# Unread products in TensorE's waits, and when the expert weights and the rotation tables are loaded

## The chip, the cores and the metric

The kernel runs on all 8 cores of one Trainium2 chip (two dies, cores 0 to 3 and 4 to 7). Each core has five engines that work side by side and meet at semaphores: TensorE (PE, matrix products; PEld is its weight load), VectorE (DVE), ScalarE (ACT), GpSimd (POOL) and SyncE (SP, which here only issues DMAs). Results of PE land in PSUM, eight banks of 2 KB per partition. PE's clock has two levels, 1.2 and 2.4 GHz; the profile gives the share of full speed that was granted, so 0.50 is the lower level. The metric is the device time of the slowest core in microseconds. Before the change three runs took 689.01 (median), 687.56 and 697.8.

## The reference, cut to what matters

The model has two layers on 2048 tokens of width 128.

```python
xn = layernorm(x)                                    # layer 0
x = x + causal_attention_16_heads(xn) + bitlinear_ffn(xn)   # hidden 512, relu squared
xn = layernorm(x)                                    # layer 1
x = x + linear_attention(xn) @ Wo + h + moe(rmsnorm(h))
#   linear_attention: q, k rotated, then relu; sum over all keys of k (v,1)^T; divided by its last column
#   h = xn + rope_causal_attention(rmsnorm(xn)) @ wo   (blocks of 256 tokens are not apart: all 2048 keys, causal)
#   moe: softmax router over 8 experts, the best 2 of them, each silu(h wg) * (h wu) @ wd, hidden 384
```

Softmax takes the maximum of a row away before exp. All arithmetic is f32 in the reference.

## The kernel before, in words

Every core computes layer 0 in full, for all 2048 tokens, since every core needs all keys and values of layer 1. In layer 1 a core has queries only for 256 tokens of its own, and the experts run on these. No data goes between cores.

**Attention** (`attention`, used by both layers) is cut into jobs: layer 0 has 16, namely four chunks of 512 queries (in the order 3, 2, 1, 0, so the longest come first) times four groups of four heads. Layer 1 has four jobs, one for each head group. A job has two halves. In the first, its *maxima*: PE makes queries-by-keys products into one of two slots of PSUM (two banks each, L799, with a product for the hidden keys at L809 where the causal edge passes), and DVE takes the maximum of every row (L996). The maxima are turned (L815) and stored as rows beside the queries (SP, L772), so that the second half needs no subtraction. In the second half come the *scores*, keys by queries, into a ring of three banks (L857); ACT takes exp of them (L928), POOL clears what is hidden (L960), and the *product* of these with the values is summed in bank 7 (L879). ACT then *moves* the sum out (L949, event "move"), PE turns it (*norm*, L820), DVE divides (L1025), PE turns back (*flip*, L825) and after all four head groups multiplies with wo (*proj*). In layer 0 the FFN's products (*network*, up at L890, down at L896) share the ring of three banks.

The two slots of maxima and the ring of scores are the only places where PE waits for DVE and ACT. The order on each engine is written by a planner (`Plan`), a model with fixed costs for every operation (0.10 us for a change between products that use half of PE's rows and products that use all of them, for instance); it emits one list of events, "unit" (one of the maxima, turns, norms, flips, projections, FFN preparations), "scores", "product", "network", "move", and every engine walks through that list. It isn't touched by the change. Scores use half of PE's rows (their tiles begin 50x128, against 128x128 of the others).

**Stages.** Up to 35 us x is loaded, normalised, multiplied with the weights, split into three bf16 parts and staged through memory into the layout of the attention. From 35.3 to 93.3 us there are only maxima (of the first jobs) with FFN products between them. From 93.3 on scores of a job run beside the maxima of later ones. From the flip of the third query chunk at 436.3 us no maxima are left: only scores, products and the last FFN products. Layer 0 ends at 484 us. Then `layer1_front` loads its tables (L1216 on SP's queue: rotation tables of 2 MB, own tables of 512 KB and smaller things), normalises, projects, rotates and stages. For each of four key chunks and for the own queries SP issues three writes of parts (`write_parts`, L94) and two reads back (`stage_parts`, L102). The first maxima of layer 1 come at 542 us, its first scores at 569 us, its end is at 643 us, then `experts` (L1578 turns the normalised tokens, L1583 the router, L1603 gate and up products, L1592 down).

**Loads of the experts.** ACT's queue issues wg, wu and wd (1.5 MB each), one behind the other, when ACT has done its part of layer 1's front, ahead of its first exp:

```python
def expert_loads(queue):                                     # L1778
    queue.dma_start(gates, a["wg"]...).then_inc(experts_in, 16)   # L1779
    queue.dma_start(ups, a["wu"]...)                              # L1780
    queue.dma_start(downs[:]..., a["wd"]...)                      # L1781
```

The rotation tables lie until then in the memory that wg's weights take.

Of the kernel before, what the change touches and what calls it, by code (L numbers as in the profile page):

```python
# [13 lines left out]
P = 128  # L14
S = 2048
T = S // P

H, D = 16, 8
HQ = 4
NQ = H // HQ  # L20

CH = 512
# [3 lines left out]
E = 8  # L26
# [644 lines left out]
def attention(nc, core, ps, tag, plan, c, qs, ks, values, masks, wo, base, out, q_staged, k_staged, probs, probs_free=(),  # L671
              more_loads=None, scalar_loads=None, before=None, base_ready=None, network=None, others=None, aside=None, between=None):
# [13 lines left out]
    others, between = others or {}, between or {}  # L686
# [70 lines left out]
    with nc.Block() as block:  # L757
# [20 lines left out]
        def _(pe):  # L778
# [4 lines left out]
            def unit(u):  # L783
# [4 lines left out]
                if kind == "max":  # L788
# [55 lines left out]
                ins.then_inc(unit_made, 1)  # L844

# [320 lines left out]
def layer1_front(core, ps, norms, first_in, sooner, later, qs, rows_of, wl, wf, tables, own_tables, cols, xcols,  # L1166
# [14 lines left out]
    flat, turn, rest = (core.sb(n, [P, RING, CH]) for n in ("flat", "turn", "rest"))  # L1181
# [5 lines left out]
    names = ("sooner", "later", "ones", "turned_hid", "cols_moved",  # L1187
             "projected", "rotated", "added", "part0", "part1", "rested", "split", "v_projected", "v_moved", "gathered", "own_moved",
             "turned_xn", "xcols_moved", "kv_projected", "v_lin_moved", "q_projected", "relued", "own_turned", "lin")
    (sooner_in, later_in, ones_made, turned_hid, cols_moved,  # L1190
# [4 lines left out]
    SOONER, LATER = 16 * len(sooner), 16 * len(later)  # L1195
# [347 lines left out]
def experts(nc, core, ps, ident, powers, weights, weights_in, small_in, hid, acc, w_router, g2, order, out):  # L1543
# [154 lines left out]
def build(nc, a, out):  # L1698
    with ExitStack() as outer:
# [13 lines left out]
        def rows_in(q):  # L1713
            return [lambda half, rows, n: q[rows, n], lambda half, rows, n: ks[rows, :, n * CH:(n + 1) * CH]]
# [10 lines left out]
        first_in = core.sem("first_in")  # L1725


        with ExitStack() as ctx0:
            w0 = Core(nc, ctx0)
            wo, bout = w0.sb("wo0", [P, P]), w0.sb("bout", [P, P])  # L1730
            qs = w0.sb("qs", [P, NC, H // 2, CH], BF16)
# [25 lines left out]
            def next_layer_loads(sp):  # L1757
# [3 lines left out]

            attention(nc, w0, ps, "a0", EVERY, c, qs, ks, values,
                      (lambda these, part, i, kc, w: c["future"][these, part], None),
                      wo, x, x, full(q_staged[0]), full(k_staged[0]), probs, parts_stored, next_layer_loads, before=front, base_ready=(biased, 1),
                      network=(cols, fcT, projT, hidden, tern, m1, uT, gate, tern_made), aside=norms.early(),
# [3 lines left out]
        with ExitStack() as ctx1:  # L1769
            w1 = Core(nc, ctx1)  # L1770
            hid_own = w1.sb("hid_own", [P, OT, P])
            gates_home, ups_home = w1.sb("gates", [P, 2 * S]), w1.sb("ups", [P, E * HID])
# [5 lines left out]
            def expert_loads(queue):  # L1778
                queue.dma_start(gates, a["wg"].rearrange("e p h -> p e h")).then_inc(experts_in, 16)  # L1779
                queue.dma_start(ups, a["wu"].rearrange("e p h -> p e h")).then_inc(experts_in, 16)  # L1780
                queue.dma_start(downs[:].rearrange("p e (c d) -> p (e c) d", c=HC),  # L1781
                                a["wd"].rearrange("e (c p) d -> p (e c) d", p=P)).then_inc(experts_in, 16)
# [6 lines left out]
            with ExitStack() as early:  # L1789
                e1 = Core(nc, early)  # L1790
                wo = e1.sb("wo1", [P, P])
                qs = e1.sb("qs_own", [P, 1, H // 2, OWN], BF16)
# [3 lines left out]
                tables, own_tables = gates_home[:].rearrange("p (y t) -> p y t", y=2), e1.sb("own_tables", [P, 4, OWN])  # L1796
                cols, xcols = ups_home[:, 0:S], ups_home[:, S:S + 2 * CH].rearrange("p (y t) -> p y t", y=2)
                by_token = e1.sb("by_token", [P, 2, T, D])
                sooner = [(tables, a["tables"].rearrange("n p t -> p n t")),
                          (own_tables[:], a["own_tables"].rearrange("n p t -> p n t"))]  # L1800
# [5 lines left out]
                    e1, ps, norms, (first_in, 32), sooner, later, qs, rows_in(qs), wl, wf, tables, own_tables, cols, xcols,  # L1806
# [5 lines left out]
                          scalar_loads=expert_loads, before=front, base_ready=own_there,  # L1812
                          others=linear_units)
            experts(nc, w1, ps, ident, c["powers"], (gates, ups, downs[:]), (experts_in, 48), (small_in, 48), hid_own, x_own,
# [73 lines left out]
```

## Time and profile before

| what | value |
|---|---|
| runs, us | 689.01 median, 687.56 to 697.8 |
| profiled execution, us | 687.06, of which span of the slowest core 685.2 |
| spans of cores 0 to 7, us | 677.6 672.0 676.6 676.8 676.4 683.2 685.2 672.8 |
| granted clock, cores 0 to 7 | 0.924 0.921 0.919 0.914 0.916 0.903 0.900 0.921 |
| busy on core 6 | PE 596.9 us (87%), DVE 506.6 (74%), ACT 403.0 (59%), POOL 122.3 (18%) |
| the stretches on core 6, us | to the first maxima 35.3, first scores 93.3, last maxima over 436.3, layer 0 over 484.3, layer 1's first maxima 542.2, first scores 569.2, attention over 642.7, end 685.2 |

All numbers of the table are from one profiled execution, except the first line. The page of the profile is of core 6, the slowest. Its stretches differ in kind, so a share over the whole span says little: each has to be looked at by itself, for who is busy, what clock PE had, and what PE waited for.

### The profile page before, as it was taken

Reading aid. Unit: us, or ns where it says so; the run is one execution under the profiler, and the core shown is the slowest. Engines: PE = TensorE matmul, PEld = TensorE weight load, DVE = VectorE, ACT = ScalarE, POOL = GpSimd, SP = SyncE. Lnnn points to the kernel's source line nnn. Section 1 sums busy time; section 2 is a strip of 40 time slices with the busy share of each in tenths; the row PEclk is TensorE's granted clock in tenths of the full one; section 3 lists DMA queues with packets and bytes.
Section 4 is the critical chain, followed back from the end, with each engine's and each line's share of the span. In section 5 each row is a group of like instructions: output and inputs, shape, how many; then the busy total and the mean of one; then the engine's idle time right before and its main releaser. Section 6 shows DMA issues by size and latency. Waiting matters only on the chain. (4 is left out here: it accounts for less than half of the span.)

```text
span 685.2 us, 12665 instructions; the slowest of 8 cores (672.0 to 685.2 us)
## 1 busy us (share of the span) xinstructions
PE 596.9 (87%) x4978; PEld 260.6 (38%) x4978; DVE 506.6 (74%) x780; ACT 403.0 (59%) x911; POOL 122.3 (18%) x167
## 2 busy tenths in 40 slices
PE   4679889999999999999999999989775249999698
PEld 1424432323222333232333344424644004456497
DVE  5778799899999988988888888551485267991254
ACT  3512158788877877888887787554135004665342
POOL 3764220101010011010011112243553000000000
PEclk9968799999999999999999999956998556999699
DMA  5995700000000000000000000000559950000000
GB/s 134 263 238 119 148 1 1 2 1 1 1 2 1 1 1 2 1 2 2 2 1 1 2 3 2 2 1 0 174 115 226 273 128 2 2 4 2 1 1 9
DMA packets 35540, 32.11 MB, mean 47 GB/s; under 512 B 7156, under 2 KB 33924, under 8 KB 35220
## 3 DMA queue, kind: packets, MB, share of 16 engines
q1 hardware_dynamic: 31560, 26.05, 15.8%
q10 hardware_dynamic: 3920, 5.24, 2.6%
q8 instruction: 40, 0.66, 0.4%
q14 instruction: 20, 0.16, 0.1%
HBM read 21.17 MB, written 9.96 MB: 45 GB/s over the span
## 5 line engine op out<-in xcount | busy, mean ns | idle before, releaser
L996 DVE TENSOR_REDUCE a_part_max<-psum 128x2 f32<-128x1024 f32 (+3 forms) x336 | 379.2, 1170 | 60.7 <-PE psum L809 36.6
L928 ACT ACTIVATE a_probs<-psum 128x512 f32<-128x512 f32 (+8 forms) x768 | 335.1, 521 | 137.2 <-PE psum L857 73.9
L879 PE MATMUL psum<-a_probs,values 128*9 128x512 f32 (+15 forms) x1792 | 180.9, 479 | 2.1 <-POOL a_probs L960 1.7
L857 PE MATMUL psum<-qs,ks 50*128 50x512 bf16 (+3 forms) x640 | 166.6, 362 | 6.4 <-ACT a_probs L928 3.8
L799 PE MATMUL psum<-ks,qs 48*128 48x512 bf16 (+3 forms) x640 | 135.8, 359 | 10.6 <-DVE a_part_max L996 6.4
L857 PEld LDWEIGHTS psum<-qs,ks 50*128 50x128 bf16 x640 | 45.8, 94 | 159.3 <-ACT a_probs L928 139.3
L960 POOL TENSOR_SCALAR_AFFINE_SELECT a_probs<-a_probs 128x512 f32<-128x512 f32 x64 | 40.8, 638 | 330.1 <-ACT a_probs L928 329.7
L799 PEld LDWEIGHTS psum<-ks,qs 48*128 48x128 bf16 x640 | 35.6, 94 | 52.7 <-DVE a_part_max L996 32.4
L879 PEld LDWEIGHTS psum<-a_probs,values 128*9 128x9 f32 x1792 | 27.4, 89 | 56.6 <-issue 40.5
L799 PE MATMUL psum<-ks,qs_own 48*128 48x512 bf16 x96 | 24.2, 472 | 27.8 <-issue 15.6
L809 PE MATMUL psum<-future,rows 64*128 64x128 bf16 (+2 forms) x384 | 36.2, 218 | 0.0
L1025 DVE RECIPROCAL a_rden<-psum 128x16 f32<-128x16 f32 (+1 forms) x20 | 4.9, 247 | 37.2 <-PE psum L820 37.1
L809 PEld LDWEIGHTS psum<-future,rows 64*128 64x128 bf16 x384 | 25.6, 96 | 8.3 <-issue 0.5
L938 ACT ACTIVATE hidden<-psum 128x512 f32<-128x512 f32 x16 | 9.6, 597 | 29.6 <-PE psum L890 29.6
L857 PE MATMUL psum<-qs_own,ks 50*128 50x256 bf16 (+15 forms) x256 | 25.7, 235 | 0.0
L820 PEld LDWEIGHTS psum<-ident,a_ctx_rows 128*128 128x128 f32 x144 | 19.7, 210 | 12.4 <-DVE a_part_max L996 8.0
L820 PE MATMUL psum<-ident,a_ctx_rows 128*128 128x36 f32 x144 | 21.7, 298 | 1.4 <-ACT a_ctx_rows L949 1.1
L890 PE MATMUL psum<-cols,fcT 128*128 128x512 f32 x32 | 22.6, 796 | 0.0
L943 ACT COPY a_down_out<-psum 128x128 f32<-128x128 f32 x16 | 4.2, 265 | 30.1 <-PE psum L896 30.1
L896 PE MATMUL psum<-projT,hidden 128*128 128x128 f32 x128 | 21.0, 319 | 1.0 <-DVE x L1049 0.8
L1622 ACT ACTIVATE moe_silu<-psum 128x256 f32<-128x256 f32 x24 | 9.0, 383 | 20.1 <-PE psum L1603 14.3
L1627 POOL TENSOR_SCALAR n_var<-n_var 128x2 f32<-128x2 f32 x1 | 0.2, 219 | 115.0 <-DVE n_var L1672 115.0
(206 smaller groups left out, 561.9 us busy)
## 6 DMA issues: line engine op xcount, KB each, us to landing
ks<-parts SPq DMA_DIRECT2D x16, 384.0 KB, 8.1
parts<-a_probs SPq DMA_DIRECT2D x8, 384.0 KB, 3.1
qs<-parts SPq DMA_DIRECT2D x8, 384.0 KB, 6.1
parts<-a_probs SPq DMA_DIRECT2D x8, 256.0 KB, 3.6
gates<-in_tables SPq DMA_DIRECT2D x1, 2048.0 KB, 9.7
parts<-parts SPq DMA_DIRECT2D x4, 384.0 KB, 5.5
gates<-in_wg ACTq DMA_DIRECT2D x1, 1536.0 KB, 12.5
ups<-in_wu ACTq DMA_DIRECT2D x1, 1536.0 KB, 18.5
```

Source lines behind the costliest of these rows:

```text
L799: ins = pe.matmul(ps[:, bank + half, m * w:(m + 1) * w], qs[rows(half, False), cq, 2 * j + pr, i * P:(i + 1) * P], ks[rows(half, False), 2 ...
L809: ins = pe.matmul(ps[:, bank + half, 0:len(prs) * w].rearrange("p (m w) -> p m w", w=w)[:, :, masked + after:], c["rows64"][these, part], ...
L820: ins = pe.matmul(ps[:, bank, i * HR:(i + 1) * HR], ctx_rows[:, n % 2, i * P:(i + 1) * P], heads_of_rows, start=True, stop=True)
L857: ins = pe.matmul(bank[:, m, skip:W], ks[rows(half, True), 2 * j + pr, t * P:(t + 1) * P], qs[rows(half, True), cq, 2 * j + pr, skip:W], s ...
L879: ins = pe.matmul(ps[32 * g:32 * g + D + 1, O0, skip:W], values[:, t, HQ * j + g, :], probs[:, k % RING, g % 2, g // 2, skip:W], start=(t ...
L890: ins = pe.matmul(ps[:, bank_of(b), :], fcT[:, what * P:(what + 1) * P], cols[:, n * CH:(n + 1) * CH], start=True, stop=True)
L896: ins = pe.matmul(ps[:, bank_of(b), 0:P], relu[:, g, what * P:(what + 1) * P], projT[:, g, :], start=(g == 0), stop=(g == G - 1))
L928: act.activation(probs[:, k % RING, half, prs[0]:prs[-1] + 1, skip:W], ps[:, bank_of(b), :].rearrange("p (h q) -> p h q", h=HB)[:, :, skip:W],
L938: act.activation(relu[:, g, :], ps[:, bank_of(e), :], ACT.Relu).then_inc(exped, 1)
L960: pool.affine_select(out=corner, in_=corner, compare_op=ALU.is_ge, fill=0.0, base=0, pattern=[[0, 2], [0, 2], [1, masked]], channel_multip ...
L996: dve.tensor_reduce(part_max[live, b, :, kc].rearrange("p (h m i) -> p h m i", h=2, m=2)[:, :, prs[0]:prs[-1] + 1, i], ps[live, bank:bank ...
L1622: act.activation(silu[:, u % G, :], ps[:, u % G, 0:OWN], ACT.Silu).then_inc(silued, 1)
```

## The change

Five edits, none of which changes a number that is computed:

1. The loads of wg, wu and wd are taken from the start of ACT's work in layer 1's attention and put behind the moves of its jobs 0, 1 and 2, one each (`loads_after`).
2. The rotation tables are no longer loaded at the start of layer 1 on SP's queue but in layer 0 on ACT's queue, behind the move of job 7. They go into the half of the queries' memory that the chunks 3 and 2 have left (`queries_home`). Small buffers of layer 1's front move into that memory and into wg's.
3. Ahead of each of the maxima that come before the first scores of a layer, after the wait for its slot, PE makes 1 (at the causal edge) or 3 (elsewhere) bf16 products 128x128 by 256 columns into the slot's own bank, which the maxima then overwrite (`early_idle`): 33 places with 81 products in layer 0, 15 places with 23 in layer 1.
4. In layer 0, from the flip of the third query chunk on, two such products follow every scores and every product event, into bank 1 (`late_idle`): 67 places (52 scores, 15 products) with 134 products.
5. In `experts` PE begins with 36 such products, before it waits for the normalised tokens.

```diff
+                    if early_idle and u < first_scored:
+                        idle(bank, 1 if masked is not None else 3)
                     for m, pr in enumerate(prs):
...
+            def idle(bank, count):
+                tile = c["rows64"][:].rearrange("p a b -> p (a b)")
+                for _ in range(count):
+                    pe.matmul(ps[:, bank, 0:2 * P], tile[:, 0:P], tile, start=True, stop=True, skip_group_check=True)
...
+            first_scored = events[next(i for i, (kind, _) in enumerate(events) if kind == "scores") - 1][1]
+            maxima_over = False
             for kind, n in events:
                 if kind == "unit":
                     unit(n)
+                    maxima_over = late_idle and n >= plan.turn[len(jobs) - 1] + 2
...
+                if maxima_over and kind in ("scores", "product"):
+                    idle(1, 2)
...
-            if scalar_loads:
-                scalar_loads(act)
...
                     act.copy(ctx_rows[:, e % 2, :], ps[:, O0, 0:W]).then_inc(ctx_moved, 1)
+                    if e in loads_after:
+                        loads_after[e](act)
...
 def experts(...):
         def _(pe):
+            tile = idle[:].rearrange("p a b -> p (a b)")
+            for _ in range(36):
+                pe.matmul(ps[:, 0, 0:2 * P], tile[:, 0:P], tile, start=True, stop=True, skip_group_check=True)
             pe.wait_ge(tok_ready, OT)
...
+            def load_tables(queue):
+                queue.dma_start(tables, a["tables"].rearrange("n p t -> p n t")).then_inc(sooner_in, 16)
             attention(nc, w0, ps, "a0", EVERY, c, qs, ks, values,
...
+                      loads_after={2 * NQ - 1: load_tables},
+                      early_idle=True, late_idle=True, network=...
...
-                          scalar_loads=expert_loads, before=front, base_ready=own_there,
-                          others=linear_units)
+                          loads_after={0: load_gates, 1: load_ups, 2: load_downs}, before=front, base_ready=own_there,
+                          others=linear_units, early_idle=True)
```

How the order of instructions moves, at the three places that matter. First PE in the last jobs of layer 0, after the maxima are over; L857 and L879 of before are L865 and L887 of the change. Before:

```order
L857 MATMUL psum<-qs,ks 128x512 x2
L879 MATMUL psum<-a_probs,values 9x256 x4
L857 MATMUL psum<-qs,ks 128x512 x2
L879 MATMUL psum<-a_probs,values 9x128 x4
L857 MATMUL psum<-qs,ks 128x384 x3
L820 MATMUL psum<-ident,a_ctx_rows 128x36 x4
```

The same place with the change (the queries' tile has another name, `queries`, and the unread products read `rows64` and stand at L852):

```order
L865 MATMUL psum<-queries,ks 128x512
L852 MATMUL psum<-rows 128x256 x2
L865 MATMUL psum<-queries,ks 128x512
L852 MATMUL psum<-rows 128x256 x2
L887 MATMUL psum<-a_probs,values 9x256 x4
L852 MATMUL psum<-rows 128x256 x2
L865 MATMUL psum<-queries,ks 128x512
```

Two scores stood side by side; now two products over all of PE's rows stand between any two of them.

Second PE among the first maxima of layer 0, where the preparation of the FFN's weights ends (L829, L830, with the change L831, L832) and FFN products (L890, now L898) begin to alternate with maxima (L799, now L801; x2 is a pair, one slot). Before:

```order
L829 MATMUL psum<-ident,tern 128x128 x4
L830 MATMUL psum<-uT,m 128x512
L799 MATMUL psum<-ks,qs 128x512 x4
L890 MATMUL psum<-cols,fcT 128x512
L799 MATMUL psum<-ks,qs 128x512 x2
```

With the change:

```order
L831 MATMUL psum<-ident,tern 128x128 x4
L832 MATMUL psum<-uT,m 128x512
L852 MATMUL psum<-rows 128x256 x3
L801 MATMUL psum<-ks,queries 128x512 x2
L852 MATMUL psum<-rows 128x256 x3
L801 MATMUL psum<-ks,queries 128x512 x2
L898 MATMUL psum<-cols,fcT 128x512
```

Each pair of maxima has three more products ahead of it on the same engine.

Third ACT's instructions and its DMA queue in layer 1. Before, the three loads stand together between the front (L1357) and the first exp (L928):

```order
L1357 ACTIVATE k_lin<-k_lin 128x512 x2
L1779 DMA gates<-in_wg 128x8x384
L1780 DMA ups<-in_wu 128x8x384
L1781 DMA downs<-in_wd 128x24x128
L928 ACTIVATE a_probs<-psum 128x512 x2
```

With the change each stands behind a move (L960) in the midst of the exps of the next job (L939); this is the last of the three:

```order
L939 ACTIVATE a_probs<-psum 128x512 x2
L939 ACTIVATE a_probs<-psum 128x2x240 x2
L960 COPY a_ctx_rows<-psum 128x256
L1807 DMA downs<-in_wd 128x24x128
L939 ACTIVATE a_probs<-psum 128x2x224 x2
```

The exps behind an issue wait on ACT until the issue is done; nothing of the front waits behind the loads any more.

## Rows read from the trace of the kernel before

**Rows 1.** Span and granted TensorE clock of each core.

```profile
core 0: 677.6 us, clock 0.924
...
core 6: 685.2 us, clock 0.900
```

**Rows 2.** Core 6, windows: length, busy PE PEld DVE ACT POOL, clock, DMA share, GB/s.

```profile
35.00:93.30 58.30, 48.04 (x223) 23.05 (x223) 46.53 (x50) 9.72 (x22) 27.30 (x27) 0.77 0.66 144
93.30:436.30 343.00, 334.93 (x2816) 110.64 (x2816) 304.21 (x344) 277.54 (x603) 33.98 (x55) 0.99 0.01 2
...
436.26:474.16 37.90, 34.72 (x215) 11.67 (x211) 14.82 (x74) 20.64 (x56) 12.65 (x20) 0.60 0.00 1
...
569.20:577.20 8.00, 8.00 (x80) 4.04 (x77) 6.41 (x6) 4.72 (x10) 0.00 (x0) 0.51 0.00 0
```

**Rows 3.** Core 0, windows, the last jobs of layer 0.

```profile
434.50:467.75 33.25, 28.07 (x215) 10.96 (x211) 14.80 (x74) 20.38 (x56) 12.05 (x20) 0.86 0.00 1
```

**Rows 4.** Core 6, timeline of the first maxima: start, us, engine, line, operation.

```profile
60.53 4.61 DVE L996 TENSOR_REDUCE a_part_max<-psum 128x2 f32<-128x1024 f32 x4
...
63.22 0.39 PE L799 MATMUL psum<-ks,qs 48*128 48x512 bf16 x2
...
64.59 0.39 PE L799 MATMUL psum<-ks,qs 48*128 48x512 bf16 x2
...
77.90 0.61 PE L799 MATMUL psum<-ks,qs 48*128 48x512 bf16 x2
...
80.45 0.61 PE L799 MATMUL psum<-ks,qs 48*128 48x512 bf16 x2
```

**Rows 5.** Core 6, PE's timeline where scores and a whole-array product alternate.

```profile
359.82 0.39 PE L857 MATMUL psum<-qs,ks 50*128 50x512 bf16 x1
360.14 0.23 PE L815 MATMUL psum<-identb,a_max_parts 128*32 128x128 bf16 x1
360.30 0.39 PE L857 MATMUL psum<-qs,ks 50*128 50x512 bf16 x1
```

**Rows 6.** Core 6, timeline of staging and loads; brackets: idle before, releaser.

```profile
529.93 0.43 ACTq L1779 DMA_DIRECT2D gates<-in_wg  x1
529.97 0.82 SPq L102 DMA_DIRECT2D qs_own<-q_parts  x2
...
530.84 2.66 SPq L94 DMA_DIRECT2D parts<-parts  x2
...
531.22 7.09 ACTq L1781 DMA_DIRECT2D downs<-in_wd  x1
...
542.19 0.61 PE L799 MATMUL psum<-ks,qs_own 48*128 48x512 bf16 x2 [15.64 <-issue]
...
547.42 0.84 SPq L102 DMA_DIRECT2D ks<-parts  x2
...
558.64 0.61 PE L799 MATMUL psum<-ks,qs_own 48*128 48x512 bf16 x2 [7.20 <-DMA ks<-parts]
```

**Rows 7.** Core 0, timeline, the same last key chunk.

```profile
534.18 1.23 SPq L102 DMA_DIRECT2D ks<-parts  x2
...
551.69 0.61 PE L799 MATMUL psum<-ks,qs_own 48*128 48x512 bf16 x2 [12.60 <-DMA ks<-parts]
```

**Rows 8.** The page's part 6: issues, KB each, median us from issue to landing.

```profile
ks<-parts SPq DMA_DIRECT2D x16, 384.0 KB, 8.1
...
qs<-parts SPq DMA_DIRECT2D x8, 384.0 KB, 6.1
...
gates<-in_tables SPq DMA_DIRECT2D x1, 2048.0 KB, 9.7
parts<-parts SPq DMA_DIRECT2D x4, 384.0 KB, 5.5
```

**Rows 9.** Core 6, timeline, the first use of the rotation tables.

```profile
497.81 0.68 DVE L1426 SCALAR_TENSOR_TENSOR flat<-psum,gates 128x512 f32<-128x512 f32 x1
```

**Rows 10.** Core 6, PE's timeline at the start of the experts.

```profile
647.08 0.69 PE L1578 MATMUL psum<-ident,moe_normed 128*128 128x128 f32 x2 [4.42 <-DVE moe_normed L1676]
```

More of the change, by code:

```diff
@@ L671, in attention @@
 def attention(nc, core, ps, tag, plan, c, qs, ks, values, masks, wo, base, out, q_staged, k_staged, probs, probs_free=(),
-              more_loads=None, scalar_loads=None, before=None, base_ready=None, network=None, others=None, aside=None, between=None):
+              more_loads=None, loads_after=None, before=None, base_ready=None, network=None, others=None, aside=None, between=None, early_idle=False, late_idle=False):
     W, TQ, HB, SB = plan.W, plan.TQ, plan.HB, plan.SB
@@ L685, in attention @@
     late_columns, late_rows = masks
-    others, between = others or {}, between or {}
+    others, between, loads_after = others or {}, between or {}, loads_after or {}
     aside_vector, aside_banks, aside_pool = aside or (None, 0, None)
@@ L1163, in early, with layer1_front @@
         return first_results, 16, first_spreads
-def layer1_front(core, ps, norms, first_in, sooner, later, qs, rows_of, wl, wf, tables, own_tables, cols, xcols,
+def layer1_front(core, ps, norms, first_in, sooner_in, sooner, later, qs, rows_of, wl, wf, tables, own_tables, cols, xcols, flat, turn, rest,
                  by_token, pick, blocks, heads, ident, x, x_own, values, parts_dram, q_parts_dram, q_staged, k_staged):
@@ L1180, in layer1_front @@
     RING = 3
-    flat, turn, rest = (core.sb(n, [P, RING, CH]) for n in ("flat", "turn", "rest"))
     PARTS = 3
@@ L1186, in layer1_front @@
     den = core.sb("den", [P, OT, H])
-    names = ("sooner", "later", "ones", "turned_hid", "cols_moved",
+    names = ("later", "ones", "turned_hid", "cols_moved",
              "projected", "rotated", "added", "part0", "part1", "rested", "split", "v_projected", "v_moved", "gathered", "own_moved",
              "turned_xn", "xcols_moved", "kv_projected", "v_lin_moved", "q_projected", "relued", "own_turned", "lin")
-    (sooner_in, later_in, ones_made, turned_hid, cols_moved,
+    (later_in, ones_made, turned_hid, cols_moved,
      projected, rotated, added, part0, part1, rested, split, v_projected, v_moved, gathered, own_moved,
@@ L1194, in layer1_front @@
     stored = [core.sem(f"f1_stored{y}") for y in range(2)]
-    SOONER, LATER = 16 * len(sooner), 16 * len(later)
+    SOONER, LATER = 16 * (1 + len(sooner)), 16 * len(later)
     UNITS = (0, 1, 2, None, 3)
@@ L1540, in layer1_front, with experts @@
             (xn_ready, norms.made(0, NC)))
-def experts(nc, core, ps, ident, powers, weights, weights_in, small_in, hid, acc, w_router, g2, order, out):
+def experts(nc, core, ps, idle, ident, powers, weights, weights_in, small_in, hid, acc, w_router, g2, order, out):
     U = E * HC
@@ L1724, in build @@
         wf, pick = core.sb("wf", [P, 5, P]), core.sb("pick", [P, 2 * P - OK])
-        first_in = core.sem("first_in")
+        first_in, sooner_in = core.sem("first_in"), core.sem("sooner_in")
+        queries_home = core.sb("queries", [P, NC * H // 2 * CH], BF16)
+        tables = queries_home[:, 2 * H // 2 * CH:].bitcast(F32).rearrange("p (y t) -> p y t", y=2)
         with ExitStack() as ctx0:
@@ L1764, in build @@
                       wo, x, x, full(q_staged[0]), full(k_staged[0]), probs, parts_stored, next_layer_loads, before=front, base_ready=(biased, 1),
-                      network=(cols, fcT, projT, hidden, tern, m1, uT, gate, tern_made), aside=norms.early(),
+                      loads_after={2 * NQ - 1: load_tables},
+                      early_idle=True, late_idle=True, network=(cols, fcT, projT, hidden, tern, m1, uT, gate, tern_made), aside=norms.early(),
                       between={7 * (i + 1): split for i, split in enumerate(late)})
@@ L1791, in build @@
                 wo = e1.sb("wo1", [P, P])
-                qs = e1.sb("qs_own", [P, 1, H // 2, OWN], BF16)
+                spare = queries_home[:, 0:2 * H // 2 * CH].bitcast(F32)
+                spare = spare.rearrange("p (r q) -> p r q", q=CH)
+                flat, rest = spare[:, 0:3], spare[:, 3:6]
+                turn = gates_home[:, 0:3 * CH].rearrange("p (r q) -> p r q", q=CH)
+                qs = spare[:, 6:8].rearrange("p r q -> p (r q)").bitcast(BF16).rearrange("p (n h q) -> p n h q", n=1, h=H // 2)
                 probs1 = e1.sb("a1_probs", [P, RING, 2, 2, OWN])
@@ L1805, in build @@
                 front, linear_units, own_there = layer1_front(
-                    e1, ps, norms, (first_in, 32), sooner, later, qs, rows_in(qs), wl, wf, tables, own_tables, cols, xcols,
+                    e1, ps, norms, (first_in, 32), sooner_in, sooner, later, qs, rows_in(qs), wl, wf, tables, own_tables, cols, xcols, flat, turn, rest,
                     by_token, pick, blocks, heads, ident, x, x_own, values, parts_dram, q_parts_dram, q_staged[1], k_staged[1])
```

15 lines of the change are left out of this document (8 added, 7 removed).

## The prediction, made before the change was timed

> **What bounds the kernel now.** I read the profile from the whole to the stretch. First the spans and clocks of the cores: core 6 ends last, 685.2 us at a granted clock of 0.900, core 0 takes 677.6 at 0.924 [rows 1]. What is slow is the cores with more time at the lower clock level, so both are followed: the slowest core after the change need not be core 6. The profiled execution took 687.06 us, 1.9 more than its longest span, and 0.3% less than the median of the runs; the sum is made against it, and 1.9 is added at the end.
>
> Then the windows by stage [rows 2]. In the long middle stage PE works 334.93 of 343.00 us at 0.99: PE's work is the bound there, and the change leaves it alone. It touches the edges, and they have other bounds:
>
> - First maxima (58.30 us): PE 48.04 busy, DVE 46.53, clock 0.77. The lower level is 0.5, so (1 - 0.77) / 0.5 of the stretch, 27 us, ran at it.
> - Last jobs: 37.90 us, PE 34.72 busy at 0.60, some 30 us of it at the lower level. Core 0 takes 33.25 us for the same work at 0.86, with PE busy 28.07 [rows 3]. What PE would need at the full level is much less: 34.72 x 0.60 = 20.8 (core 6), 28.07 x 0.86 = 24.1 (core 0); the lower one holds less of what does not scale, so I take 20.5. The rest on core 0, 13 us, is PE waiting for exp, clearing and FFN results in turns, and the remains of the lower level.
> - Front of layer 1: PE waits. The own queries are issued at 529.97, the product that needs them starts at 542.19; the last key chunk is issued at 547.42 and its product starts at 558.64, after 7.20 us in which PE waits for it [rows 6]. On core 0 that wait is 12.60 [rows 7]. Meanwhile 4.5 MB of expert weights, issued from 529.93 on, are in flight; nobody needs them before the experts begin at 647.08 [rows 6, 10].
> - First scores of layer 1: 8.00 us with PE busy all 8.00 at 0.51 [rows 2].
> - Experts: PE waits 4.42 us before 647.08 [rows 10].
>
> **The change, part by part.** An unread product has 256 columns: at one column a clock 0.107 us at the full level, 0.213 at the lower. That is an estimate from a scores row: 512 columns start 0.32 before the next instruction [rows 5], 0.213 for the columns and 0.10 over.
>
> *Unread products in the last jobs.* 134 x 0.107 = 14.3 us of PE. They also part what stood together: scores use half of PE's rows, the products all. The row above says what that costs: 359.82 to 360.14 is 0.32 for 0.213 of columns, so 0.10 over when a whole-array product follows; the way back, 360.14 to 360.30, is 0.16 for 128 columns (0.053), again 0.10 over [rows 5]. With 52 scores that is 104 changes, 10.4 to 10.7 us; I take 10.7. PE then needs 20.5 + 14.3 + 10.7 = 45.5 us if it is at the full level all the time and never waits. On core 6 the stage took 37.90: **+7.5**. On core 0 33.25: **+12**. Bounds: if the changes are free, or lie in waits that are there anyway, 20.5 + 14.3 = 34.8 (core 6 -3, core 0 +1.5). If the level stays where it was on core 6, 45.5 / 0.60 = 76 us (+38). I take 45.5: the gap of rows 5 is of the same engine, the same two kinds of tiles, and with the full level granted PE has no longer anything to wait for, since ACT is busy only 20.64 us in the stage.
>
> *Unread products among the first maxima.* 81 of them. A pair of maxima with an FFN product between takes 1.37 us (63.22 to 64.59) at the full level and 2.55 (77.90 to 80.45) at the lower [rows 4]; a maximum on DVE takes 4.61 / 4 = 1.15. Where no FFN product stands, PE has room under DVE's 1.15 and three products (0.32) are hidden by it; if DVE were faster, they would cost 0.32 a pair. By the planner's list 20 pairs have an FFN product, and PE bounds them: 1.70 with three products at the full level, 3.19 at the lower. With 27 of 58 us at the lower level, about eight of the 20 are there on core 6. Best: all run at the full level, 12 x 0.33 - 8 x 0.85 = -3. Worst: the levels stay, 12 x 0.33 + 8 x 0.64 = +9. I take **0** on core 6, nearer the better end, since more work in the waits is what the stage lacks before its lower stretches, and **+2.5** on core 0, which has fewer lower stretches to win back (0.924 against 0.900).
>
> *Expert weights later.* Without them the own queries should take what a read of 384 KB takes in layer 0, 6.1 [rows 8]: 529.97 + 6.1 = 536.1 instead of 542.19. Eight pairs at DVE's 1.15 bring PE to 545.3. The last write is issued at 530.84, takes 2.66 to issue [rows 6] and 5.5 to land, the read behind it 8.1 [rows 8]: 547. The product started at 558.64, so **-12** on core 6 (-13 if the eight pairs bound, since the medians hold contended transfers too). Core 0: 534.18 + 8.1 = 542.3 against 551.69 [rows 7], **-9.5**. If the wait is due to the staging's own traffic, it keeps most of it: -3. Nothing hides this gain: PE waits for nothing else there, and DVE, next in line, has 1.15 a pair.
>
> *Layer 1's clock.* 23 products, again in waits. If they bring the full level forward, the 8.00 us of rows 2 shrink to about 4: **-4** on core 6, -3 on core 0. Bounds: -5 and +2 (23 x 0.107, none hidden).
>
> *The three issues on ACT.* An issue holds ACT: 0.43 for wg, 7.09 for wd, behind two others in the same queue [rows 6]. Each now stands alone in the queue, but in the midst of exps, for which PE waits with the scores' ring. **+1**, nearer the short row, because the long one has two loads ahead of it; bounds 0 and +7. The last is issued behind the move of job 2, with a whole job still to come, so the weights land before the experts ask.
>
> *Rotation tables early.* 2 MB landed 9.7 us after their issue [rows 8], and their first use at 497.81 stands without idle time that a DMA ended [rows 9]: **0**. Freed SP time matters only to small loads behind it. On ACT's queue in layer 0 the issue stands between exps of the middle stage; about 0.4 (the issue of wg took 0.43 [rows 6]) in a stage where ACT is busy 277.54 of 343 us [rows 2].
>
> *Experts.* 36 x 0.107 = 3.9 us at the full level, 7.7 at the lower, against 4.42 of waiting [rows 10]. **+1** (-1 to +4).
>
> Sum, core 6: 685.2 + 0 + 7.5 - 12 - 4 + 1 + 1 = 678.7. Core 0: 677.6 + 2.5 + 12 - 9.5 - 3 + 1 + 1 = 681.6. Core 0 (or one like it) becomes the slowest; with 1.9 around the span 683.5, rounded to **683 us**, 0.9% under the median.
>
> **A rule weighed.** Rows 2 show PE at 0.51 with 8.00 of 8.00 us busy, and 0.60 with 34.72 of 37.90. The Trainium skill, page "TensorE: Matmul & The Clock Gate", section "HAM oscillation — how this bites in real kernels", says that PE loses its full clock through idle gaps between bursts. By that rule the last jobs, filled without gaps, would be at the full level and 45.5 us stands; by the rows a busy PE can still be at the lower one, and then 76 us. The measurement decides, so the second stays a rival.
>
> **The rivals.**
>
> *R1, the unread products lie in waits.* Core 0's stage has PE idle for 5 of its 33.25 us, and more of it held back by the lower level [rows 3]. If scores and whole-array products follow each other without the 0.10, the stage needs 34.8: core 0 681.6 - 10.7 = 670.9, with 1.9 **673 us**, faster. For it: rows 5 are one place, and part of the 0.32 may be a weight load that a bf16 product needn't repeat. Against: both directions show the same 0.10. The Trainium skill, page "TensorEngine Tiling (Array Packing)", section "Key Properties", says that changing the tiling mode drains TensorE, with no figure; the trace agrees, with that 0.10.
>
> *R2, the level stays low in the last jobs; this ends slower.* For it: the rows of the rule above; what the level follows is not plain from busy time. Against: on core 0 the same instructions had 0.86, and bf16 products follow in close order now. Price on a core like 6: 76 - 45.5 = 30, 678.7 + 30 + 1.9 = **711 us**. It passes the 2% bound when the stage's mean level on the slowest core stays under about 0.65 (45.5 / 0.65 = 70, 678.7 + 24.5 + 1.9 = 705).
>
> *R3, the early products cost.* The levels of the first maxima stay and the +9 of the worst case comes: 678.7 + 9 + 1.9 = **690**.
>
> *R4, staging is bound by its own traffic.* Core 0 gets -3 instead of -9.5: 681.6 + 6.5 + 1.9 = **690**. For it: the median of a key chunk's landing is 8.1 also in layer 0, where no experts load. Against: 534.18 to 551.69 on core 0 [rows 7] is twice that.
>
> **How the numbers follow.** Forecast 0.57 (677 to 689 by itself, from the bounds of early products and ACT's issues), R1 0.21, R3 0.07, R4 0.08, R2 0.07. About 2% is what a measurement of this kernel can tell from no change: under 675.2 is faster, over 702.8 slower. Faster: most of R1 and the lowest tenth of the forecast, 0.22. Slower: R2 and a few bad sums, 0.09. Same: 0.69. The range takes in R1, R3, R4: 671 to 698; outside are R2 and the tails.
>
> **What would show it.** Right: in the last jobs PE busy nearly without a gap, clock near 1, stage of 43 to 48 us on every core, alike on cores 0 and 6; in layer 1's front the last key chunk's product 8 to 10 us after its issue, and 10 to 12 us sooner behind layer 0's end than now; the first scores of layer 1 at the full level. R1: that stage under 37 us. R2: 0.5 in it with PE busy. R3: first maxima longer than 60 us on core 6. R4: PE waits over 5 us for the key chunk still. I would be wrong above all by the size of the change between half and whole array, since 104 of them weigh more than any other term.

## The result and the profile after

The changed kernel took 692.79 us (median; 690.42 to 703.43), the kernel before on the same chip 687.33 (685.09 to 697.8). The ratio is 1.0076, 95% interval 1.0048 to 1.0105: slower by 0.8%, where 683 us, 0.9% faster, had been forecast. Each ratio is to the kernel before on the same chip. Some executions, and some cores of a profile, run at a lower clock whatever the kernel: ratios leave such executions out, the last column of the table below leaves out such cores (0 and 1 in e1 and e2), and medians leave nothing out.

The spans and clocks of the cores after the change (compare [rows 1]):

```profile
core 0: 684.8 us, clock 0.945
core 1: 690.5 us, clock 0.941
...
core 6: 690.0 us, clock 0.943
```

Every core has a higher clock than before (core 6: 0.943 for 0.900) and yet every core ends later. The full level has cost more than it is worth, as e1 shows below. The windows of core 6 show where (length, then busy PE PEld DVE ACT POOL, clock, DMA share, GB/s); in order the first maxima, the last jobs, layer 1's maxima before its first scores, its first scores (compare [rows 2]):

```profile
37.20:96.60 59.40, 54.15 (x304) 27.23 (x303) 46.92 (x49) 9.50 (x21) 26.04 (x26) 0.86 0.62 142
...
441.00:490.00 49.00, 49.00 (x352) 19.33 (x348) 14.88 (x74) 25.04 (x57) 13.07 (x20) 1.00 0.00 1
...
550.30:572.90 22.60, 20.71 (x80) 4.40 (x80) 18.76 (x20) 0.00 (x0) 0.00 (x0) 0.50 0.27 42
...
573.00:581.00 8.00, 8.00 (x80) 3.96 (x77) 6.38 (x6) 4.72 (x10) 0.00 (x0) 0.50 0.01 2
```

In the last jobs PE works 49.00 of 49.00 us at 1.00: the level is what was hoped for, and PE's own work is now the bound. From here on the stage is cut from the third flip to the last transposes; so cut, it took 39.1 us on core 6 before (rows 2 end a little sooner, at 37.90). In layer 1 the level is still 0.50, in the maxima and in the first scores.

What fills the 49 us stands in PE's timeline of core 1 (start, us, operation):

```profile
455.17 0.39 PE L852 MATMUL psum<-rows 128*128 128x256 bf16 x2
455.49 0.28 PE L865 MATMUL psum<-queries,ks 50*128 50x256 bf16 x1
455.70 0.39 PE L852 MATMUL psum<-rows 128*128 128x256 bf16 x2
456.03 0.28 PE L865 MATMUL psum<-queries,ks 50*128 50x256 bf16 x1
...
457.10 0.83 PE L887 MATMUL psum<-a_probs,values 128*9 128x384 f32 x8
457.87 0.39 PE L852 MATMUL psum<-rows 128*128 128x256 bf16 x2
```

A scores product of 256 columns (0.107 at the full level) occupies 455.49 to 455.70, 0.21; two unread ones (0.213) occupy 0.32. Each change of tile adds 0.10 to 0.11, as [rows 5] said. The products with the values pay it too, since their tile is 128*9 and not 128x128: they take 0.34, 0.55, 0.77 and 0.98 for 128, 256, 384 and 512 columns (the third is 457.10 to 457.87), so 0.21 for each 128 columns and 0.12 to 0.13 over. They paid it in the kernel before as well, core 6 before:

```profile
430.57 0.83 PE L879 MATMUL psum<-a_probs,values 128*9 128x384 f32 x8
431.33 0.50 PE L857 MATMUL psum<-qs,ks 50*128 50x384 bf16 x3
431.76 0.62 PE L879 MATMUL psum<-a_probs,values 128*9 128x256 f32 x8
```

The product of 384 columns takes 0.76 there too. The three scores behind it take 0.43 with a change in it, where three of 384 columns one after the other would be 0.48 without any: two of them, over different halves of PE's rows, run side by side.

The expert loads are where they were put (the last line is wd's), and the staging is rid of them. Core 6, SP's queue, PE and ACT's queue (compare [rows 6]):

```profile
544.67 0.82 SPq L102 DMA_DIRECT2D queries<-q_parts  x2
552.00 0.84 SPq L102 DMA_DIRECT2D ks<-parts  x2
...
550.00 0.37 PE L852 MATMUL psum<-rows 128*128 128x256 bf16 x1 [8.35 <-issue]
...
630.65 0.85 ACTq L1807 DMA_DIRECT2D downs<-in_wd  x1
```

From the issue of the own queries to the first work of PE that waits for them it was 12.2 us and is 5.3; the last key chunk is issued 7.3 us behind the queries instead of 17.4, and PE no longer waits for it.

The stages of all kernels follow, each the mean of eight cores of one profile, worked out from the times on PE's timeline. Kernels that are alike in a stretch differ there by up to 2 us (first maxima without early products 54.9 to 56.6, last jobs without late ones 36.0 to 38.2), so a smaller difference says nothing by itself.

| kernel | ratio to before | first maxima to first scores | last jobs (third flip to last transposes) | layer 0's end to layer 1's first scores | first scores to end of attention |
|---|---|---|---|---|---|
| before | 1 | 55.6 | 36.0 (33.1 to 39.1) | 82.2 | 72.8 |
| the change | 1.0076 | 60.3 | 49.0 | 72.7 | 72.6 |
| e1 no late products | 0.990 | 60.5 | 37.4 | 72.5 | 72.1 |
| e2 transfers only | 0.987 | 54.9 | 37.3 | 70.1 | 73.1 |
| e3 no early products | 0.996 | 55.1 | 48.9 | 70.5 | 73.1 |
| e4 late, half the rows | 0.990 | 60.8 | 38.2 | 72.9 | 72.2 |
| e5 one late product | 1.022 | 60.4 | 58.3 (48.5 to 61.8) | 73.2 | 72.5 |
| e6 half rows, one | 0.979 | 55.7 | 36.1 | 70.5 | 72.5 |
| e7 tables back | 0.982 | 55.6 | 38.2 | 70.0 | 73.0 |
| e8 layer 1 twice | 0.981 | 56.6 | 36.3 | 72.8 | 71.5 |
| e9 late grouped, 134 | 0.998 | 60.9 | 43.4 | 73.1 | 71.6 |
| e10 late grouped, 67 | 0.994 | 60.5 | 41.6 | 72.4 | 72.3 |

### The profile page after: what moved, and what is told of

Read it like the earlier page. It is cut to its first block and busy times, and to the rows that moved or that the text cites. A ratio compares the mean times of both kernels' runs of the same rounds, so it can differ in the third digit from the quotient of the medians.

```text
span 690.5 us, 13213 instructions; the slowest of 8 cores (680.4 to 690.5 us)
## 1 busy us (share of the span) xinstructions
PE 628.9 (91%) x5252; PEld 279.8 (41%) x5252; DVE 506.9 (73%) x780; ACT 407.0 (59%) x911; POOL 121.9 (18%) x167
## 5 line engine op out<-in xcount | busy, mean ns | idle before, releaser
L939 ACT ACTIVATE a_probs<-psum 128x512 f32<-128x512 f32 (+8 forms) x768 | 338.6, 521 | 131.6 <-PE psum L865 78.3
L865 PE MATMUL psum<-queries,ks 50*128 50x512 bf16 (+17 forms) x896 | 195.0, 319 | 4.8 <-ACT a_probs L939 2.9
L887 PE MATMUL psum<-a_probs,values 128*9 128x512 f32 (+15 forms) x1792 | 174.6, 463 | 0.4 <-ACT a_ctx_rows L960 0.4
L801 PE MATMUL psum<-ks,queries 48*128 48x512 bf16 (+3 forms) x736 | 157.8, 369 | 2.5 <-DVE a_part_max L1009 1.1
L865 PEld LDWEIGHTS psum<-queries,ks 50*128 50x128 bf16 x896 | 58.5, 94 | 169.8 <-ACT a_probs L939 136.7
L852 PE MATMUL psum<-rows 128*128 128x256 bf16 x238 | 49.8, 297 | 15.7 <-issue 8.4
L801 PEld LDWEIGHTS psum<-ks,queries 48*128 48x128 bf16 x736 | 41.1, 94 | 41.3 <-DVE a_part_max L1009 23.6
L887 PEld LDWEIGHTS psum<-a_probs,values 128*9 128x9 f32 x1792 | 27.1, 88 | 51.6 <-issue 38.0
L852 PEld LDWEIGHTS psum<-rows 128*128 128x128 bf16 x238 | 17.8, 101 | 52.7 <-issue 33.8
L904 PE MATMUL psum<-projT,hidden 128*128 128x128 f32 x128 | 20.4, 314 | 0.8 <-DVE x L1062 0.8
L985 POOL TENSOR_TENSOR hidden<-hidden 128x512 f32<-128x512 f32 x16 | 16.6, 1039 | 18.9 <-ACT hidden L949 18.9
L904 PEld LDWEIGHTS psum<-projT,hidden 128*128 128x128 f32 x128 | 17.7, 217 | 3.5 <-issue 2.2
```

The costliest lines, as they stand in the source:

```text
L801: ins = pe.matmul(ps[:, bank + half, m * w:(m + 1) * w], qs[rows(half, False), cq, 2 * j + pr, i * P:(i + 1) * P], ks[rows(half, False), 2 ...
L852: pe.matmul(ps[:, bank, 0:2 * P], tile[:, 0:P], tile, start=True, stop=True, skip_group_check=True)
L865: ins = pe.matmul(bank[:, m, skip:W], ks[rows(half, True), 2 * j + pr, t * P:(t + 1) * P], qs[rows(half, True), cq, 2 * j + pr, skip:W], s ...
L887: ins = pe.matmul(ps[32 * g:32 * g + D + 1, O0, skip:W], values[:, t, HQ * j + g, :], probs[:, k % RING, g % 2, g // 2, skip:W], start=(t ...
L904: ins = pe.matmul(ps[:, bank_of(b), 0:P], relu[:, g, what * P:(what + 1) * P], projT[:, g, :], start=(g == 0), stop=(g == G - 1))
L939: act.activation(probs[:, k % RING, half, prs[0]:prs[-1] + 1, skip:W], ps[:, bank_of(b), :].rearrange("p (h q) -> p h q", h=HB)[:, :, skip:W],
```

## The experiments

**e1, no late products.**

```diff
-  early_idle=True, late_idle=True, network=...
+  early_idle=True, network=...
```

> The change without the unread products in the last jobs of layer 0. Theory A (those products are PE's own time, 49.0 us of work without a gap where the stage took 33 to 39 before): the stage from the third flip to the last transposes is back at 33 to 39 us with mean clock 0.6 to 0.86, the time is 692.8 - 10 to 13 = 680 to 683. Rival B (the full clock they give is worth as much, and what made the change slower lies elsewhere): within 3 us of 692.8.

Measured 682.1 us, ratio 0.990 (0.985 to 0.994); last jobs 37.4 us, core 6:

```profile
434.90:472.70 37.80, 33.42 (x216) 11.69 (x213) 14.81 (x74) 21.09 (x57) 12.90 (x20) 0.68 0.00 1
```

The level falls to 0.68 and the stage is 11 us shorter. Theory A holds, B falls: 134 products cost more than the level that they buy.

**e2, the transfers alone.**

```diff
-  early_idle=True, late_idle=True, network=...        (layer 0)
+  network=...
-  others=linear_units, early_idle=True)               (layer 1)
+  others=linear_units)
-  for _ in range(36):                                 (experts)
-      pe.matmul(ps[:, 0, 0:2 * P], tile[:, 0:P], tile, ...)
```

> The change with none of its 274 unread products: only the later expert loads and the earlier tables. Theory A (transfers and products are apart; the transfers give what the stretch from layer 0's end to layer 1's first scores lost, 82.2 to 72.6 us in the mean of the cores): 687.3 - 9 = 678, the stretch at 72 to 74. Rival C (part of that stretch's gain came from the 23 products in layer 1 or from entering it at the full clock): stretch of 76 or more, time 682 or more.

679.06 us, ratio 0.987 (0.982 to 0.992). The stretch to layer 1's first scores takes 70.1, 12.1 us less than before and less than A's 72 to 74. A holds, C falls the other way round: with the 23 products of layer 1 the gain was 9.6, and 2.1 of the difference lie in the maxima themselves. Those of core 6 say why:

```profile
526.90:547.40 20.50, 14.54 (x57) 2.62 (x58) 18.17 (x20) 0.00 (x0) 0.00 (x0) 0.50 0.31 56
```

DVE is busy 18.17 of 20.50 us here; with the 23 products PE at half speed is busy 20.71 of 22.60 (the third window of the change above).

**e3, no early products in either layer.**

```diff
-  early_idle=True, late_idle=True, network=...        (layer 0)
+  late_idle=True, network=...
-  others=linear_units, early_idle=True)               (layer 1)
+  others=linear_units)
```

> The change without the unread products ahead of the first maxima, in both layers. Theory A (in layer 0 81 x 0.107 us are mostly paid, +4.7 us in the mean from before; in layer 1 they change nothing): first scores 4 to 5 us earlier in the mean, layer 1's stretches unchanged within 1 us, 688 to 689. Rival D (they lie in waits, and the later first scores are chance): within 2 us of 692.8.

685.92 us, ratio 0.996 (0.993 to 1.000). First maxima to first scores 55.1 instead of 60.3, layer 1's maxima 20.5 on every core. A's direction holds and D falls; the gain is larger than A's 4 to 5, because the 23 products of layer 1 were not free. Core 6:

```profile
37.40:93.00 55.60, 46.27 (x223) 22.73 (x225) 46.57 (x49) 9.56 (x21) 25.86 (x25) 0.79 0.68 149
```

Here the clock is 0.79 and the stretch 55.60, with the early products 0.86 and 59.40.

**e4, the late products over half of PE's rows.**

```diff
-                    idle(1, 2)
+                    half_idle(n % SB % 2 if kind == "scores" else 0, 2)
+  def half_idle(half, count):
+      tile = c["rows64"][64 * half:64 * half + 64].rearrange("p a b -> p (a b)")
+      for _ in range(count):
+          pe.matmul(ps[:, 1 + 2 * half, 0:2 * P], tile[:, 0:P], tile, ...)
```

> The late unread products made over half of PE's rows (64x128, the half of the scores before them, each half with a bank of its own) instead of all rows; as many, as long. Theory A (0.10 us is the price of changing between half and whole array, about 130 times in the stage): the stage falls from 49.0 to 34 to 40 us if the clock stays full, time 680 to 684. Rival E (the 0.10 is paid between any two products of other tiles): stage 47 to 49, time 691 to 693. Rival F (products over half the rows do not hold the clock up): granted clock 0.6 to 0.85 in the stage, 36 to 45 us.

681.31 us, ratio 0.990 (0.988 to 0.993). Core 2:

```profile
440.20:478.60 38.40, 36.20 (x350) 18.49 (x347) 14.83 (x74) 21.56 (x57) 13.03 (x20) 0.91 0.01 1
```

As many products of as many columns, 38.2 us instead of 49.0: E and F fall. Two things change at once, though. Changes between half and whole array go: the timeline has 41 changes of tile where the change has 134, by an estimate at 0.106 each 9.9 us. And a product over one half of the rows can run beside a score over the other: between 452.28 and 453.09, in 0.81 us, the timeline has 2560 columns, which are 1.07 one after the other. How much each gives is not told apart by this run, whose level is lower and which waits again; e9 comes nearer.

**e5, one late product instead of two.**

```diff
-                    idle(1, 2)
+                    idle(1, 1)
```

> The change with one unread product instead of two behind each event of the last jobs (67 instead of 134), still over all of PE's rows. Theory A (49.0 us is PE's sum of columns and of changes between half and whole array; the changes stay): 49.0 - 67 x 0.109 = 41.7 us, time 692.8 - 7 = 686. Rival E (each unread product costs its 0.107 and a fixed 0.10 of its own, changes or not): 49.0 - 67 x 0.21 = 35, time 679.

A miss of both theories: 702.48 us, ratio 1.022 (1.017 to 1.026). Half as many products, and the stage takes 58.3 us instead of 49.0. Core 4, two windows, and its timeline:

```profile
440.00:500.00 60.00, 60.00 (x272) 19.68 (x272) 14.49 (x74) 24.38 (x56) 13.04 (x20) 0.58 0.00 1
450.00:490.00 40.00, 40.00 (x163) 12.19 (x155) 10.13 (x48) 15.25 (x35) 8.81 (x14) 0.50 0.00 1
```

```profile
460.22 0.40 PE L852 MATMUL psum<-rows 128*128 128x256 bf16 x1
460.55 0.60 PE L865 MATMUL psum<-queries,ks 50*128 50x512 bf16 x1
461.09 0.40 PE L852 MATMUL psum<-rows 128*128 128x256 bf16 x1
```

PE is busy 60.00 of 60 us, and the level is 0.50 for 40 of them and 0.58 over all. A score of 512 columns takes 0.54: 0.427 at the lower level, and 0.11 for the change, as at the full one. This is R2 of the prediction in a kernel with fewer unread products than the change, and about at R2's price: (45.5 - 7.2) / 0.60 = 64 us, against 61.8 on cores 4 to 7. The whole-array product takes the scores out of their pairs and adds its changes, as two did. But from 440 to 490 us the clock is 0.59 to 0.62 on six cores (0.67 and 0.83 on the others), under the 0.68 to 0.78 that e1 has in the stage with none. Why the level falls is not shown.

**e6, one product over half the rows, and nothing else beside the transfers.**

```diff
 (as e2, but in layer 0)
+  late_idle=True
-                    idle(1, 2)
+                    half_idle(n % SB % 2 if kind == "scores" else 0, 1)
```

> The loads as in the change, no unread products but in the last jobs of layer 0, there one over half of PE's rows behind each event. Theory A (two such make 38.2 us with PE busy 36.2 of 38.4 at 0.91; without any the stage is 33 to 38 by the level that a core happens to have): 34 to 36 us on every core, 1 to 2 us better than the transfers alone, 677 to 679. Rival G (the level falls again, and the products are pure work): 38 to 41, 681 to 683.

674.25 us, ratio 0.979 (0.974 to 0.985): the lowest of all, and it beats both kernels. Core 0:

```profile
435.00:466.00 31.00, 27.62 (x245) 11.13 (x238) 13.80 (x72) 19.91 (x53) 12.61 (x20) 0.89 0.01 1
```

The level is 0.89 and the stage 36.1 us in the mean, 35.5 to 36.7 on seven cores and 38.7 on one. G falls. That it is better than the transfers alone is not shown: without late products the stage took 36.0 to 38.2 in the mean of a profile, and e7's ratio of 0.982 (0.976 to 0.987) overlaps.

**e7, the rotation tables back in layer 1.**

```diff
-  loads_after={2 * NQ - 1: load_tables},
-  sooner = [(own_tables, ...)]
+  sooner = [(tables, a["tables"]...), (own_tables, ...)]
 (and no unread products, as e2)
```

> The expert loads job by job, but the rotation tables again at the start of layer 1 on SP's queue, and no unread products. Theory A (the tables were hidden, the whole gain is the expert loads'): stretch from layer 0's end to layer 1's first scores 70 us as with both, time 679. Rival H (2 MB ahead of the smaller loads cost something too; with both the stretch fell by 12, more than the 9.5 to 12 expected): 72 to 75 us, 681 to 684.

675.63 us, and 70.0 us to layer 1's first scores. A holds: the tables were hidden, the whole gain of the transfers is the expert loads'. H falls.

**e8, the early products of layer 1 alone, twice as many.**

```diff
-                        idle(bank, 1 if masked is not None else 3)
+                        idle(bank, 2 if masked is not None else 6)
 (in layer 1 only; no other unread products)
```

> The loads as in the change, and of the unread products only those ahead of layer 1's first maxima, twice as many (6 or 2 at a place, 46 in all). Theory A (at the lower level they only make PE the bound of that stretch): from the first maxima to the first scores 20.5 us with none, 22.6 with 23, so 25 to 27 with 46, granted clock 0.5, layer 1's scores not faster; time 684 to 686. Rival I (23 were too few to lift the level, more do): clock near 1 from some point of the stretch on, first scores at the full level, stretch 21 to 23, time 676 to 679.

Ratio 0.981 (0.976 to 0.987), as e7 has without any. Core 6, the maxima and then the first scores:

```profile
529.50:551.10 21.60, 17.97 (x102) 5.32 (x102) 17.99 (x20) 0.00 (x0) 0.00 (x0) 0.82 0.27 44
551.10:559.10 8.00, 8.00 (x95) 4.19 (x94) 6.63 (x7) 5.47 (x12) 0.00 (x0) 0.63 0.01 2
```

I is right on the level of the maxima: 0.82, where 23 products left 0.50, and the stretch 21.6 us instead of A's 25 to 27. But the level falls again before the scores that need it (0.63 in them). Attention gains 1.0 to 1.5 us against e6's and e7's 72.5 and 73.0, and the stretch ahead of it takes 2.3 to 2.8 more. No gain.

**e9 and e10, the late products set together.**

```diff
-                if maxima_over and kind in ("scores", "product"):
-                    idle(1, 2)
+                if maxima_over and (kind == "product" or kind == "scores" and n % 2):
+                    idle(1, 4 if kind == "scores" else 2)       (e9; e10 has 2 and 1)
```

> The change with its 134 late products over all of PE's rows set together: four behind every second scores event, two behind every product event, so that two scores (one for each half of PE's rows) stand side by side again. Theory A (the price is in the changes between half and whole array, 0.10 each, and in scores that no longer run in pairs): about 50 of 131 changes go (-5.2), the pairs give 15872 columns / 2 / 2.4 GHz = 3.3, the stage falls from 49.0 to 40 or 41 us at the full level, time 684. Rival E (each unread product costs the same wherever it stands): only the pairs' 3.3 come back, 45 to 46 us, time 689.

> The same places with half as many (two behind every second scores event, one behind a product event: 67, as many as in the run with one behind each event, where the stage took 48 to 62 us at levels of 0.5 to 0.6). Theory K (there the level fell because every score was parted from its pair and PE spent its time in changes): level mostly full, 35 to 38 us, time 679 to 681. Rival J (67 unread products are too few to hold the level up, wherever they stand): granted clock under 0.75, stage 42 us or more, time 687 or more.

e9: 687.11 us, ratio 0.998 (0.996 to 1.001); the stage falls from 49.0 to 43.4 with the same 134 products, more than E's 3.3 and less than A's 8.5. Core 2, window and timeline:

```profile
440.00:480.00 40.00, 39.49 (x324) 18.14 (x323) 14.43 (x73) 22.04 (x55) 13.04 (x20) 1.00 0.01 1
```

```profile
454.02 0.39 PE L865 MATMUL psum<-queries,ks 50*128 50x512 bf16 x2
454.35 0.61 PE L852 MATMUL psum<-rows 128*128 128x256 bf16 x4
455.46 0.41 PE L887 MATMUL psum<-a_probs,values 128*9 128x128 f32 x8 [0.51 <-POOL a_probs L973]
```

Two scores of 512 columns now take 454.02 to 454.35 together, 0.33 for what took 0.32 each. The timeline counts 92 changes of tile where the change had 134, so 42 x 0.106 = 4.5 us, and 19 of the 26 pairs run side by side, 2.4 us of columns; 0.5 goes to a wait that comes back (for POOL). That makes 6.4, and core 2 gained 6.0. Both prices are real; A put the gain about 3 us too high.

e10: 684.77 us, ratio 0.994 (0.991 to 0.997); stage 41.6 us. Core 2:

```profile
440.00:478.00 38.00, 36.34 (x252) 14.01 (x251) 14.71 (x74) 20.93 (x55) 11.59 (x19) 0.87 0.00 1
```

As many products as took the stage to 58.3 in e5 leave it at 41.6, at a clock of 0.87 where six cores had 0.59 to 0.62: their number did not let the level fall there, their place did. K is right on that and too low by 4 us or more on the stage; J's stage of 42 us is as near, though its clock (under 0.75) and time fall. The places differ in changes of tile and in pairs at once, so what holds the level is not settled by this pair.

## Why the prediction was wrong

683 us was forecast, faster, and 692.79 came, slower. The step that failed is the price of the unread products: in the last jobs, in the first maxima and in layer 1 the clock that they were to buy was counted too high or their own cost too low, by 2.7 to 2.9 us each on core 0. There, on what the forecast took as the slowest core, 681.6 was forecast and 684.8 measured; on core 6 it was 678.7 and 690.0, 11.3 off. By its terms, for core 0 first:

- **Last jobs**: +12 forecast, +14.8 measured (core 6: +7.5 and +9.9). The level (1.00), PE's work without a gap and the price of a change were as said. The timeline of the stage has 134 changes of tile, but 37 of them were there before, into and out of the products with the values above all; so 97 were added, 10.3 us at 0.106, where 10.7 was taken. Two other things were missed. Of the scores' 26 pairs 17 (core 0) and 19 (core 6) ran side by side before and none does now, which is 1.7 and 2.1 us of columns: the forecast says that the products part what stood together, and prices only the changes. And PE's own work at the full level was taken too low, from busy time times clock, 20.5. In the 48.9 us of the change the unread columns are 14.3 and 134 changes at 0.106 are 14.2, which leaves 20.4 for the rest with all pairs parted; less the pairs and with 37 changes the kernel before needs 22.3 to 22.7 by this estimate. Lost pairs and own work, less 0.4 for the changes, are the 3.4 us between 45.5 and 48.9. R1 falls: the products lay in no waits.
- **First maxima**: +2.5 forecast, +5.3 measured (core 6: 0 and +1.3; mean +4.7, and -5.2 when undone, e3). The bounds held, the choice near the better end did not. The pitch is as worked out: on core 1 1.70 us at the full level, 3.18 at the lower:

```profile
52.98 0.39 PE L801 MATMUL psum<-ks,queries 48*128 48x512 bf16 x2
...
54.68 0.39 PE L801 MATMUL psum<-ks,queries 48*128 48x512 bf16 x2
...
77.88 0.60 PE L801 MATMUL psum<-ks,queries 48*128 48x512 bf16 x2
...
81.06 0.61 PE L801 MATMUL psum<-ks,queries 48*128 48x512 bf16 x2
```

  But the lower stretches remain for the most part (on core 6 a clock of 0.86 instead of 0.77, by an estimate from these 17 us at the lower level instead of 27), and the 20 pairs at 0.33 are paid. In the mean this is half of R3's +9; by R3's own sign, over 60 us on core 6, it did not come: 59.4.
- **Layer 1's clock**: -3 forecast, -0.3 measured (core 6: -4 and 0.0). The first scores still run at 0.50. 23 products do not bring the level up there, and cost 2.1 us of the maxima. With 46 the level comes up and is lost again before it counts (e8).
- **Expert loads**: -9.5 forecast; from layer 0's end to layer 1's first scores -12.2 measured on core 0 with the 23 products in it (core 6: -12 and -10.9), in the mean -12.1 without them (e2). The mechanism was right and a little larger than said: PE no longer waits for the last key chunk at all. R4 falls.
- **Tables** 0, and 0 measured (e7). **ACT's issues** +1: wd's issue took 0.85 us for 7.09 before, nothing to be seen in the scores. **Experts** +1, +0.3 in the mean measured (core 6: +1.0): there the 36 products hold the turn of the tokens back by 3 us, and the gate products then run at the full level. No run takes these 36 out alone.

```profile
647.37 6.74 PE L1590 MATMUL psum<-rows 128*128 128x256 bf16 x36 [0.99 <-PEq L757]
653.94 0.38 PE L1593 MATMUL psum<-ident,moe_normed 128*128 128x128 f32 x2
```

- **The core that ends last**: the forecast followed two cores, and core 1 ended at 690.5, the fastest before at 672.0. This is 5.7 of the 9 us between forecast and profile, but no mechanism: in the seven executions of the change on record the last core is 7, 1, 5, 6, 5, 7, and once 2 with 7. Core 1 began its first maxima 3.7 us later than before, core 6 2.0 later, core 0 3.1 sooner, where the change does nothing. That core 0's sum is only 3.2 off is in part luck: this head start and the expert loads, 2.7 better than forecast, stand against three terms that were each 2.7 to 2.9 too good. The mean of the eight cores is the firmer figure: 677.6 before and 685.9 after, +8.3, and the stages of the table with the experts give +4.7 + 13.0 - 9.6 - 0.2 + 0.3 = 8.2.

So the side was decided by small terms with one sign: the unread products cost 13.0 + 4.7 + 2.5 us in the mean (2.5 is 12.1 less 9.6), about 8 more than the transfers give back (12.1). The forecast had them at 14.5 minus 3 on core 0. That they are a loss in the last jobs was in the forecast; that none of their other places pays was not.

On R2 the last jobs of the change were at 1.00, as the forecast said. The rule of the Trainium skill (page "TensorE: Matmul & The Clock Gate", section "HAM oscillation — how this bites in real kernels"), by which idle gaps cost PE its clock, does not cover e5: there, on core 4, PE is busy 40.00 of 40.00 us and the level is 0.50. The measurement decides, and what a stretch without gaps has to contain for the full level is left open here.

## What to carry to other kernels

Work that is put into an engine's waits has to be counted with what it parts: here 134 products cost 14.3 us in columns, 10.3 in added changes of tile, and about 2 in pairs of scores that no longer run side by side. Undo the parts of a bundle one by one before it is kept: the bundle was 0.8% slower, its one useful part, the expert loads behind the jobs, is about 1.5% faster (0.982 and 0.987 in two kernels), and a higher clock was no sign of a shorter time. With several cores on the same work, which one ends last changes from execution to execution; a forecast holds better for the mean of the cores than for one that it follows.

## What was not expected of the hardware

- A change of tile on PE costs 0.10 to 0.11 us at both clock levels (rows of the change and of e5), and the products of 128*9 pay it as scores do (0.12 to 0.13).
- The level can stay at 0.50 for 40 us with PE busy all the time (e5, core 4), and one unread product behind each event gave a lower level in the stage (0.59 to 0.62 on six of eight cores) than none (0.68 to 0.78, e1) or two (1.00).
- With products over half of the rows the level was 0.86 to 0.92 in the stage on 15 of 16 cores (0.79 on the other), and the stage no longer than without any (38.2 and 36.1 us in the mean, against 36.0 to 38.2; e4, e6); two scores over different halves take together what one takes alone (0.33 for two of 512 columns).
